# Windowed attention by 64 queries and 128 keys with 64x64 score tiles; the delta stage's keys-by-state product scaled on ScalarE

**Profiler page.** One profiled execution on the slowest core, in us unless ns is written; L12 is line 12 of the kernel. 1 busy time (PEld: TensorE's weight loads), 2 busy tenths in 40 slices (PEclk: granted clock), 3 DMA queues, 4 the chain that ended last, 5 costly groups with the idle time before them and its releaser, 6 DMA issues. The chain is left out here.

```text
span 1381.1 us, 44178 instructions; the slowest of 8 cores (1369.8 to 1381.1 us)
## 1 busy us (share of the span) xinstructions
PE 972.4 (70%) x19786; PEld 797.5 (58%) x19786; DVE 1021.9 (74%) x1429; ACT 552.5 (40%) x792; POOL 698.3 (51%) x667
## 2 busy tenths in 40 slices
PE   2352608579669668887968888796878558966884
PEld 1122307468468557767858676785868326843673
DVE  6673398999999999797977989797795265535643
ACT  1353205236326326152633625263344245624561
POOL 4200816626537985955787595678720364017302
PEclk9765556577678576867868676786768777977896
DMA  3001000000000000000000000000000520000000
GB/s 74 0 32 39 8 3 6 4 6 7 4 7 3 6 2 5 8 6 8 5 11 8 5 8 5 9 5 10 9 2 8 159 69 0 1 1 0 1 1 10
DMA packets 42652, 19.19 MB, mean 14 GB/s; under 512 B 32806, under 2 KB 40144, under 8 KB 42464
## 3 DMA queue, kind: packets, MB, share of 16 engines
q1 hardware_dynamic: 41600, 16.01, 4.6%
q10 hardware_dynamic: 864, 0.36, 0.1%
HBM read 12.59 MB, written 3.77 MB: 12 GB/s over the span
## 5 line engine op out<-in xcount | busy, mean ns | idle before, releaser
L1104 POOL TENSOR_TENSOR delta_rotated<-delta_x,cs 128x512 f32<-128x512 f32 x208 | 273.8, 1337 | 241.5 <-ACT delta_x L994 222.4
L1136 POOL TENSOR_TENSOR delta_w<-delta_v,modew 128x512 f32<-128x512 f32 x64 | 87.3, 1393 | 167.9 <-PE ps_chain L870 167.9
L1107 POOL TENSOR_TENSOR delta_kq<-delta_rotated 128x256 f32<-128x256 f32 x208 | 160.9, 795 | 0.0
L801 PE MATMUL ps_wide<-delta_kq 64*64 64x128 f32 (+1 forms) x2048 | 101.9, 370 | 66.0 <-DVE delta_akq L1182 65.6
L801 PEld LDWEIGHTS ps_wide<-delta_kq 64*64 64x64 f32 x2048 | 83.5, 212 | 82.4 <-DVE delta_akq L1182 81.4
L1019 ACT ACTIVATE delta_akq<-delta_invt 32x1024 f32<-32x1024 f32 x64 | 129.1, 2018 | 3.0 <-DVE delta_invt L1266 1.6
L816 PE MATMUL ps_room<-turn,delta_kq 64*64 64x64 f32 x1920 | 49.5, 266 | 94.9 <-DVE delta_kt L1276 80.9
L870 PE MATMUL ps_chain<-delta_w,delta_akq 64*64 64x64 f32 x2048 | 91.9, 272 | 18.4 <-ACT delta_akq L1034 18.4
L870 PEld LDWEIGHTS ps_chain<-delta_w,delta_akq 64*64 64x64 f32 x2048 | 89.7, 186 | 25.7 <-ACT delta_akq L1034 25.7
L816 PEld LDWEIGHTS ps_room<-turn,delta_kq 64*64 64x64 f32 x1920 | 44.8, 177 | 98.1 <-DVE delta_kt L1276 82.5
L1013 ACT ACTIVATE ps_room<-ps_room 128x512 f32<-128x512 f32 x40 | 23.3, 582 | 194.6 <-PE ps_room L786 194.6
(11 more groups left out here) (267 smaller groups left out, 2314.5 us busy)
## 6 DMA issues: line engine op xcount, KB each, us to landing
delta_since<-scratch_rows_s SPq DMA_DIRECT2D x128, 5.0 KB
kept_wqkv<-in_wqkv SPq DMA_DIRECT2D x2, 768.0 KB
wh<-in_Wh SPq DMA_DIRECT2D x10, 128.0 KB, 3.5
scratch_rows_s<-setup_rows SPq DMA_DIRECT2D x2, 640.0 KB
scratch_o_s<-delta_across SPq DMA_DIRECT2D x20, 64.0 KB, 2.4
scratch_gate_s<-setup_gate SPq DMA_DIRECT2D x2, 400.0 KB, 2.7
mix_oin<-scratch_o_s SPq DMA_DIRECT2D x1, 768.0 KB, 8.2
kept_w<-in_w SPq DMA_DIRECT2D x2, 341.0 KB
```

The costliest lines, as they stand in the source:

```text
L801: mm = nc.tensor.matmul(wide_kq[half(r), mode_at(e, g), 0:both, :], of_head[:, 0, :], of_head[:, 0:both, :], start=True, stop=True)
L1104: nc.gpsimd.tensor_tensor(rotated[r][:], x, cs[:, :, 2 * b + r], ALU.mult).then_inc(q["rot_product"], 1)
L1107: nc.gpsimd.tensor_tensor(kq[n.n % 2][:, 2 * b + r, :, j, :], rotated[r][:, 0], rotated[r][:, 1], ALU.add).then_inc(done, 1)
L1136: nc.gpsimd.tensor_tensor(w_[b][:], times(v_[:, b, :], M), over(modew[:, b * M:(b + 1) * M], DV), ALU.mult).then_inc(q["vm_ready"], 1)
```

**Timings so far.**

- time, median of 3 runs: 1384.03 us (1380.78 to 1385.81)
- profiled execution: its time, its span: 1382.88 us, 1381.1 us
- busy over the span: PE, DVE, ACT, POOL: 972.4, 1021.9, 552.5, 698.3 us
- 200 to 1060 us (delta stage), 860 us: PE, DVE, ACT busy; granted clock: 675.5, 749.9, 354.4 us; 0.72
- 1150 to 1225 us (in the first attention): PE, DVE, ACT busy; granted clock: 59.6, 40.5, 41.8 us of 75; 0.88
- 1295 to 1381 us (most of the second attention, and the end): PE, DVE, ACT busy; granted clock: 60.9, 42.5, 36.9 us of 86; 0.86

**Task.**

```python
# 1. gated delta rule with M = 8 modes per head, H = 8 heads, DK = DV = 64; x is [4, 1024, 128]
def step(S, inp):
    q_t, k_t, v_t, b_g, b_beta = inp
    S = S * jnp.exp(b_g)[..., None, None]
    kv = jnp.einsum('mbhk,mbhkv->mbhv', k_t, S)
    dv = (v_t[None] - kv) * b_beta[..., None]
    S = S + k_t[..., :, None] * dv[..., None, :]
    return (S, jnp.einsum('mbhk,mbhkv->mbhv', q_t, S))
# modes mixed, sigmoid gate, @ Wo, residual, layer norm

# 2. two layers, WINDOW = 64, 8 heads of 64
def local_attention(q, k, v):
    bq = q.reshape(b, h, w, WINDOW, d) * QK_SCALE            # QK_SCALE = 8
    bk, bv = look_around(k by windows), look_around(v by windows)   # window before + own: 128 keys
    sim = jnp.einsum('bhwid,bhwjd->bhwij', bq, bk)
    mask = (i < j) | (i > j + WINDOW) | (j == -1)
    attn = softmax(where(mask, -max, sim))
    return jnp.einsum('bhwij,bhwjd->bhwid', attn, bv)
def _layer(x, ...):
    h = shift_token(x); q, k, v = split(h @ wqkv)
    q, k = rotary_xpos(l2norm(q) * qs, l2norm(k) * ksc)
    x = x + local_attention(q, k, v) @ wo
    h = layernorm(shift_token(x)) @ w1 + b1
    return x + (h_a * gelu(h_g)) @ w2 + b2
# residual and layer norm at the end
```

**Patch.** In the delta stage, the scaling of the keys' product by the gates moves from DVE (one instruction for 128x512) to ACT (eight instructions of 128x64 each, as each takes one scalar for a partition), after ACT's other work of the period. In the attention, a unit has scores of 64 queries with 128 keys for two windows `w` and two heads `e`, each from a 64x64 tile (query columns and head rows), so a partition of the scores holds a query of head `e` and window `w`. The keys of all chunks lie side by side in one buffer `kt`, after 64 zeroed columns. The values of a chunk are projected twice, once for its own tokens and once for the 128 tokens that begin 64 earlier. The maximum is subtracted by DVE from the scores, in place of a bias given to the exponential. Fewer buffers are zeroed at the start of the attention part.

```diff
+            def scale_state_part(n, b):
+                k, l = divmod(b, 2)
+                if b == 0:
+                    act.wait_ge(gates_in[n.n % 2], gates_loaded(n))
+                act.wait_ge(q["ks_ps"], 2 * (n.n - 1) + k + 1)
+                for e in range(2):
+                    for g in range(PAIRS):
+                        o = (l * PAIRS + g) * DV
+                        i = mode_at(e, g)
+                        part = of_heads[:, k, e, o:o + DV]
+                        ins = nc.scalar.activation(part, part, ACT.Copy, scale=gates[n.n % 2][:, b, i:i + 1])
+                ins.then_inc(q["ks_scaled"], 1)
...
                     if m.full:
                         scale_outputs(m)
+                    if n:
+                        for b in range(L):
+                            scale_state_part(n, b)
...
             def less_state(n, b):
                 k, l = divmod(b, 2)
-                dve.wait_ge(gates_in[n.n % 2], gates_loaded(n))
-                dve.wait_ge(q["ks_ps"], 2 * (n.n - 1) + k + 1)
                 of_lane = of_heads[:, k, :, l * PAIRS * DV:(l + 1) * PAIRS * DV].rearrange("p e (g v) -> p e g v", g=PAIRS)
-                gate = gates[n.n % 2][:, b, 0:M].rearrange("p (e g) -> p e g", e=2)
-                nc.vector.tensor_tensor(of_lane, of_lane, gate.unsqueeze(3).broadcast_to([P, 2, PAIRS, DV]),
-                                        ALU.mult).then_inc(q["ks_scaled"], 1)
-                dve.wait_ge(q["ks_scaled"], nth(n.n - 1, b))
+                dve.wait_ge(q["ks_scaled"], nth(n.n - 1, b | 1))
...
-    kept["kbd"] = [sb(f"kbd{c}", [P, PAIRS, 2, C]) for c in range(NF + 1)]
-    kept["v"] = [sb(f"v{c}", [P, H, DK + 1]) for c in range(NF + 1)]
+    kept["kt"] = sb("kt", [P, PAIRS, WINDOW + NF * C])
+    kept["v"] = [sb(f"v{c}", [P, 2, H, DK + 1]) for c in range(NF)]
...
                     nc.tensor.matmul(ps_start[n][:, 0:512], ht[:, n * C:(n + 1) * C], wqkv[:, 1024:1536], start=True,
-                                     stop=True).then_inc(q["v_ps"], 1)
+                                     stop=True)
+                    own = slice(WINDOW if n == 0 else 0, P)
+                    first = n * C - WINDOW
+                    nc.tensor.matmul(ps_start[n][own, 512:1024], ht[:, max(first, 0):first + P], wqkv[:, 1024:1536],
+                                     start=True, stop=True).then_inc(q["v_ps"], 1)
...
-                    out = ps[b].rearrange("p (e w c) -> p e w c", e=2, w=2)
-                    nc.tensor.matmul(out[:, :, 0], qt[c][:, pair, :], kbd[c - 1][:, pair], start=True, stop=True)
-                    nc.tensor.matmul(out[:, :, 1], qt[c][:, pair, :], kbd[c][:, pair], start=True,
-                                     stop=True).then_inc(q["sim_ps"], 1)
+                    for w in range(2):
+                        for e in range(2):
+                            own = slice(e * AD, (e + 1) * AD)
+                            first = c * C + w * WINDOW
+                            mm = nc.tensor.matmul(ps[b][own, w * C:(w + 1) * C], qt[c][own, pair, w * WINDOW:(w + 1) * WINDOW],
+                                                  kt[own, pair, first:first + C], start=True, stop=True)
+                    mm.then_inc(q["sim_ps"], 1)
...
-                    for j in range(4):
-                        tr = nc.tensor.transpose(ps[b][:, j * C:(j + 1) * C], sim[b][:, j * C:(j + 1) * C], ident[:])
+                    for w in range(2):
+                        tr = nc.tensor.transpose(ps[b][:, (2 + w) * C:(3 + w) * C], sim[b][:, w, :], ident[:])
...
-                        nc.tensor.matmul(ps[b][:, o:o + 2 * (AD + 1)], pt[b][:, 2 * e * C:(2 * e + 1) * C],
-                                         v[c - 1][:, both, :], start=True, stop=False)
-                        mm = nc.tensor.matmul(ps[b][:, o:o + 2 * (AD + 1)], pt[b][:, (2 * e + 1) * C:(2 * e + 2) * C],
-                                              v[c][:, both, :], start=False, stop=True)
+                        for w in range(2):
+                            own = slice(w * WINDOW, (w + 1) * WINDOW)
+                            mm = nc.tensor.matmul(ps[b][own, e * (AD + 1):(e + 1) * (AD + 1)],
+                                                  pt[b][:, w, e * WINDOW:(e + 1) * WINDOW], v[c][:, 1 - w, 2 * pair + e, :],
+                                                  start=True, stop=True)
...
-                    for j in range(2):
-                        keys = sim[n % ROOMS][:, j * 2 * C:(j + 1) * 2 * C]
-                        ex = nc.scalar.activation(keys, keys, ACT.Exp, bias=bias[:, n, j:j + 1], scale=8.0)
-                    ex.then_inc(q["exp_ready"], 1)
+                    nc.scalar.activation(sim[n % ROOMS][:], sim[n % ROOMS][:], ACT.Exp, scale=8.0).then_inc(q["exp_ready"], 1)
...
-                    nc.vector.tensor_scalar(bias[:, n, :], top[:, n, :], -8.0, 0.0, ALU.mult,
-                                            ALU.add).then_inc(q["bias_ready"], 1)
+                    nc.vector.tensor_tensor(sim[b][:], sim[b][:], over(top[:, n, :], C),
+                                            ALU.subtract).then_inc(q["lowered"], 1)
```

More of the change, by code:

```diff
@@ L168, in by_chunk @@
         return a.reshape(NF, C, -1).transpose(1, 0, 2).reshape(C, -1).astype(f32)
-    tq, tk = i[:, None], np.arange(2 * P)[None, :] - P
+    tq, tk = i[:, None] % WINDOW, np.arange(2 * WINDOW)[None, :] - WINDOW
     seen = (tk <= tq) & (tq - tk <= WINDOW)
@@ L1343, in kept_buffers @@
     kept = {k: [sb(f"{k}{layer}", shape) for layer in range(DEPTH)] for k, shape in per_layer.items()}
-    for k, shape in {"ident": [P, P], "moved": [P, 2, P], "mask": [P, 2, 2 * C], "x0": [P, NF, D], "x": [P, NF, D],
+    for k, shape in {"ident": [P, P], "moved": [P, 2, P], "mask": [P, 2, 2 * WINDOW], "x0": [P, NF, D], "x": [P, NF, D],
                      "xt": [P, NF * C + 1], "minus_half": [P, 16]}.items():
         kept[k] = sb(k, shape)
-    kept["kbd"] = [sb(f"kbd{c}", [P, PAIRS, 2, C]) for c in range(NF + 1)]
-    kept["v"] = [sb(f"v{c}", [P, H, DK + 1]) for c in range(NF + 1)]
+    kept["kt"] = sb("kt", [P, PAIRS, WINDOW + NF * C])
+    kept["v"] = [sb(f"v{c}", [P, 2, H, DK + 1]) for c in range(NF)]
     return kept
@@ L1456, in _ @@
             nc.gpsimd.memset(minus_half[:], -0.5).then_inc(q["started"], 1)
[L1457 to L1461, removed]
+            nc.gpsimd.memset(kept["kt"][:, :, 0:WINDOW], 0.0)
+            for c in range(NF):
+                nc.gpsimd.memset(kept["v"][c][:] if c == 0 else kept["v"][c][:, :, :, DK:DK + 1], 1.0).then_inc(q["started"], 1)
             for c in range(NF):
@@ L1534, in attend @@
         qt = [sb(f"qt{c}", [P, PAIRS, C]) for c in range(NF)]
-        kbd, v = kept["kbd"], kept["v"]
-        sim = [sb(f"sim{b}", [P, 2 * 2 * C]) for b in range(ROOMS)]
-        pt = [sb(f"pt{b}", [P, 2 * 2 * C]) for b in range(ROOMS)]
+        kt, v = kept["kt"], kept["v"]
+        sim = [sb(f"sim{b}", [P, 2, C]) for b in range(ROOMS)]
+        pt = [sb(f"pt{b}", [P, 2, C]) for b in range(ROOMS)]
         top = sb("top", [P, UNITS * NF, 2])
-        bias = sb("bias", [P, UNITS * NF, 2])
         oh = [sb(f"oh{c}", [P, AH, AD + 1]) for c in range(NF)]
@@ L1548, in attend @@
                  "sq_ready ss_ready clipped rn_ready sin_ready cos_ready summed rot_ready qkt_ps qkt_copied "
-                 "sim_ps masked topped bias_ready exp_ready pt_ps pt_copied pv_ps pv_copied "
+                 "sim_ps masked topped lowered exp_ready pt_ps pt_copied pv_ps pv_copied "
                  "rec_ready on_ready ont_ps ont_copied wo_ps x_ready").split()
@@ L1634, in _ @@
                     for e in range(2):
-                        o = e * (2 * C - (AD + 1))
-                        both = slice(2 * pair, 2 * pair + 2)
-                        nc.tensor.matmul(ps[b][:, o:o + 2 * (AD + 1)], pt[b][:, 2 * e * C:(2 * e + 1) * C],
-                                         v[c - 1][:, both, :], start=True, stop=False)
-                        mm = nc.tensor.matmul(ps[b][:, o:o + 2 * (AD + 1)], pt[b][:, (2 * e + 1) * C:(2 * e + 2) * C],
-                                              v[c][:, both, :], start=False, stop=True)
+                        for w in range(2):
[3 more added lines that the diff above has]
+                                                  start=True, stop=True)
                     mm.then_inc(q["pv_ps"], 1)
@@ L1676, in _ @@
                     act.wait_ge(q["v_ps"], n + 1)
-                    nc.scalar.activation(v[n][:, :, 0:AD], ps_start[n][:, 0:512].rearrange("p (h d) -> p h d", h=AH),
-                                         ACT.Copy).then_inc(q["v_copied"], 1)
+                    if n == 0:
+                        nc.scalar.activation(v[n][WINDOW:, 1, :, 0:AD],
+                                             ps_start[n][WINDOW:, 512:1024].rearrange("p (h d) -> p h d", h=AH), ACT.Copy)
+                        nc.scalar.activation(v[n][:, 0, :, 0:AD], ps_start[n][:, 0:512].rearrange("p (h d) -> p h d", h=AH),
```

(34 more changed lines are left out.)

**Effect.** Faster: a run takes 1.4% less time than it did.

The changed kernel takes 1364.7 us (median of 4 runs, 1363.04 to 1369.9) against 1384.92 us for the kernel before on the same chip. The ratio is 0.9864, with a 95% interval of 0.9834 to 0.9893. All ratios here compare undisturbed runs only and can differ a little from the quotient of the medians beside them. The forecast was 1350 us, range 1331 to 1368, so the time lies inside the range near its upper end; the way was right, and the gain, 18.8 us by the ratio, was a little over half of the 34 us that were expected.

A forecast was written before the change was run, and what follows sets the result against it. The prediction took the loop of DVE and PE to bound the delta stage's lanes and PE the attention. Gains of 10 us and 24 us, 34 us together, gave 1350 us, range 1331 to 1368.

The forecast's parts named there:

- 10 and 24 us: Predicted gains: 10 us in the delta stage (0.7 us for each of 15 periods) and 24 us in the attention.
- two thirds of 7.5 us: Attention: ten more value projections of 512 columns cost about 7.5 us, taken off before two thirds of the remainder was kept.
- two thirds of 34 to 50 us: Attention units: 0.85 to 1.25 us less for each of 40 units, 34 to 50 us before deductions.
- the multiplication of the first of four lanes is the only one that delays the others: Delta stage: only the first of DVE's four 0.69 us products delays the other lanes; three become idle time.
- ScalarE has room for 32 small activations a period: Delta stage: 32 activations of 128x64 on ACT, some 7 us, fit in its 9.49 us of idle time.
- "PE is the limit", 2.36 us a unit, and two thirds of 26 to 42 us saved in all units: Attention: PE-bound units go from 2.36 to 1.1 to 1.5 us; two thirds of the saving after projections, 24 us, counts.
- a lower clock only as the way to a slower kernel: Attention stages: TensorE granted a lower clock, with small-tile issue and delta-stage ACT waits, gives about 1395 us; slower: chance 0.03.
- the likeliest case: Whole kernel: the predicted 1350 us; faster by over 0.5% was given a chance of 0.92.
- The value of the scores in small tiles: Attention: a unit's scores in 64x64 tiles, two able to run side by side, take 0.45 to 0.8 us instead of 0.86.

**Why the prediction had the way right and the gain too large.**

**Main cause.** Both halves of the change made the kernel faster, and they nearly add: with the delta stage's change alone it took 1375.12 us and with the attention's alone 1373.51 us, against 1385.42 us before, ratios 0.9929 and 0.9909, 9.8 and 12.6 us. The forecast gave 10 and 24 us, so the whole miss lies in the attention. About half of it is the second projection of the values, counted at two thirds of 7.5 us, 5 us: without it the kernel was 10.1 us faster. The other half lies in the units (a chunk of 128 tokens and a pair of heads), whose smaller matmuls were counted at two thirds of 34 to 50 us, 28 us, where 12.6 and 10.1 us make 22.7 us: in the first chunks of a layer that work was saved from idle time, and in the later ones TensorE's granted clock fell (from 1.00 to 0.80 in the fourth chunk).

**Delta stage: the multiplication of the first of four lanes is the only one that delays the others.** Right. The reading was that from the second lane on the loop goes through TensorE (1.99 us of matmuls, then VectorE's 1.23 us product). With ScalarE scaling the first lane alone and VectorE the other three the kernel took 1376.54 us, 9.3 us faster, as good as moving all four (9.8 us). Moving the other three only raised VectorE's wait for TensorE before the decayed products from 35.9 to 61.8 us. The forecast was 10 us; measured 9.8.

**ScalarE has room for 32 small activations a period.** Right: about 7 us were expected, they took 6.65 us and ended 2.38 us before ScalarE's next task.

**Attention: "PE is the limit", 2.36 us a unit, and two thirds of 26 to 42 us saved in all units.** This step failed. The work that small tiles save was sized right: TensorE's busy time with the units in both layers fell from 102.5 to 61.6 us (means of the eight cores), 41 us where 34 to 50 were forecast. What failed is how much of it becomes time, for two reasons. (Two thirds of 26 to 42 us is also 23 us and not 24.)

The first is that the rows read for a unit came from the fourth of five chunks (chunk 3, counted from 0), and were taken to stand for all. The start of a layer and its first two chunks, 61 of 108.2 us, wait for the preparation of later chunks (projection, copies, rotation, transposes), and they took 61.0 us before and 61.7 after. When TensorE's scores, transposes and weighing were all done twice in these two chunks the kernel was no slower: 1359.75 us against 1364.7. At an equal clock (0.89 and 0.90) TensorE was busy in chunk 1 for 13.75 us instead of 10.94, and the chunk took 17.8 instead of 17.9 us. The unit work saved there was saved from idle time. Only about half of a layer could gain: chunk 2 went from 14.3 to 11.4 us, chunk 3 from 12.8 to 11.4, and the rest from 20.2 to 17.6.

The second is the clock. TensorE had been granted its full 2.4 GHz throughout chunk 3 before, and with the smaller tiles the mean fell from 1.00 to 0.80 of it, in chunk 2 from 0.88 to 0.73. That this costs time is seen within the changed kernel: of the 16 passes through chunk 3 on eight cores the one at full clock took 9.4 us, those at 0.84 took 10.8 to 10.9 us, and those at 0.72 took 12.3 us, hardly less than the 12.7 to 12.9 us before. The forecast had named a lower clock only as the way to a slower kernel, and the likeliest case paid nothing for it. Where the unit work was done twice in the first two chunks, the clock in chunk 3 was 0.98, and that chunk, with the same instructions, took 9.6 instead of 11.4 us in the mean: 1.8 us of the 3.2 us that it could have gained had been given back. With its own TensorE work doubled, chunk 3 ran at 0.99 and took 11.6 us, so there the work saved by single instead of double matmuls and the clock lost nearly cancel.

The Trainium skill, "TensorE: Matmul & The Clock Gate", section "What's actually happening", says that the throttled state is the default and that activity releases it. The traces agree as far as they go: the clock of chunk 3 was 1.00 with large tiles, 0.80 with small ones, and 0.98 or 0.99 when work was added before or in it.

**The second value projection at 7.5 us of TensorE time, of which a part counts.** Mis-sized. The ten of them keep TensorE busy for 14.6 us (core 0). Without them and the longer copy, which leaves half of the values out of the result, the kernel took 1354.57 us, 10.1 us less than the changed kernel. The second projection sits on the chain where TensorE often runs at half clock, 1.92 us for one projection in the second chunk, and its copy makes ScalarE's 1.02 us where 0.60 us had been. So the first two chunks pay for it, 3.2 us a layer (18.7 to 17.2 and 17.9 to 16.2 us without it). Without it they are 2.4 us shorter than before the change (18.6 and 17.2 us), so something else in the change does save time there; that it is the keys' copy, one of 0.59 us on ScalarE where there were two, would fit and was not tried. Part of the 10.1 us goes with the clock, as chunk 3 ran at 0.91 without the projection and was 1.2 us shorter in each layer.

**The value of the scores in small tiles.** Right at full clock: eight instructions for a unit's scores in 0.65 us, within the 0.45 to 0.8 us expected and below the 0.86 us before; the Trainium skill, "TensorEngine Tiling (Array Packing)", section "Key Properties", says that different tiles can work in parallel, and four matmuls of 128 columns in 0.65 us, where two of 256 took 0.86 us, agree in part: less time for as many columns, but not half of it. At half clock they take 1.12 us, more than the large tiles at full clock.

**What stays open.** The runs show that the first chunks don't wait for TensorE's unit work and do wait for the value projection; how the rest of their chain divides among copies, rotation and powers was not tried. That time in chunk 3 follows the clock is shown within one kernel; what in TensorE's work lowered the clock is not. The clock was full with TensorE busy for 11.52 of 13.0 us in the kernel before, 0.84 with 9.38 of 11.0 us in the changed kernel, and full again with 7.88 of 9.5 us where the work of the first two chunks was doubled, so the busy share of the chunk alone does not tell. That the doubled work makes the whole kernel faster is not shown either: 1359.75 against 1364.7 us were not measured side by side, and the intervals of the ratios (0.9762 to 0.9852 and 0.9834 to 0.9893) overlap.

**What to carry to other kernels.**

Read the pace of every stretch before a saving per unit is multiplied by the number of units: a steady-looking unit late in a pipeline says nothing of the chunks in which the next inputs are still prepared. When work is taken from TensorE where other engines then leave gaps, price the rest of that stretch at both clocks, and look at every core, as one core's clock in a short stretch is not the others'. In a loop of two engines, compare what each needs for a turn before moving work off one: what counted here, 9.3 of 9.8 us, was the multiplication ahead of the loop.

**What the runs showed that was not expected.**

- Twice TensorE's unit work in the first two chunks, 12.5 us more of busy time, did not make the kernel slower (1359.75 us against 1364.7 us); the granted clock in the chunk behind it rose from 0.80 to 0.98 and that chunk went from 11.4 to 9.6 us.
- Twice the unit work in chunk 3 cost it 0.2 us in the mean (11.4 to 11.6 us), while the clock went from 0.80 to 0.99; at full clock it cost 2.1 us (9.4 to 11.5 us).
- The same chunk of the same kernel took 9.4, 10.8 or 12.3 us from core to core, at a clock of 1.00, 0.84 or 0.72.
- The last feed-forward, with the same code, took 34.2 instead of 32.9 us, with the clock at 0.65 instead of 0.69.
- 32 activations of 128x64 within PSUM followed each other every 0.21 us (6.65 us), though a single one is shown with 0.40 us.
